# Gates by tanh, the group norm's root as a power on GpSimd, copies and norms on two engines each, and a new order of all items

**Profile.** One profiled execution on the slowest core, in us unless ns is written; L12 is line 12 of the kernel. 1 busy time (PEld: TensorE's weight loads), 2 busy tenths in 40 slices (PEclk: granted clock), 3 DMA queues, 4 the chain that ended last, 5 costly groups with the idle time before them and its releaser, 6 DMA issues. The chain is left out here.

```text
span 268.4 us, 6267 instructions
## 1 busy us (share of the span) xinstructions
PE 246.8 (92%) x2069; PEld 179.7 (67%) x2069; DVE 194.1 (72%) x518; ACT 161.0 (60%) x654; POOL 86.3 (32%) x182
## 2 busy tenths in 40 slices
PE   8889999999999999999787768999999999999990
PEld 4445666757665776575474545767789788888990
DVE  2788999999999999999999999975684720020213
ACT  4799888889899767988711151354246724184120
POOL 0260024106145713353826564245303110000124
PEclk9999999999999999999999999999999999999998
DMA  6992000000000071000000000000000000000011
GB/s 157 374 302 96 2 1 4 0 2 2 4 2 0 4 266 50 0 4 0 2 1 2 0 2 1 1 2 0 2 2 1 0 2 0 0 0 2 1 39 39
DMA packets 4382, 9.22 MB, mean 34 GB/s; under 512 B 728, under 2 KB 2815, under 8 KB 4223
## 3 DMA queue, kind: packets, MB, share of 16 engines
q1 hardware_dynamic: 4350, 8.83, 9.6%
HBM read 8.30 MB, written 0.52 MB: 33 GB/s over the span
## 5 line engine op out<-in xcount | busy, mean ns | idle before, releaser
L583 ACT ACTIVATE probs<-ps,nmax 128x128 f32<-128x128 f32 x256 | 91.1, 399 | 10.9 <-DVE nmax L696 10.7
L583 ACT ACTIVATION_READ_ACCUMULATOR probs<-ps,nmax 128x1 f32 x256 | 60.3, 238 | 0.0
L1179 PE MATMUL ps<-hid,wh 128*128 128x256 f32 x256 | 57.0, 380 | 0.1
L543 POOL TENSOR_TENSOR rstd<-vpe,mhalf 128x2 f32<-128x2 f32 x24 | 16.8, 702 | 115.0 <-DVE vpe L817 115.0
L1179 PEld LDWEIGHTS ps<-hid,wh 128*128 128x128 f32 x256 | 48.1, 190 | 7.6 <-issue 1.2
L696 DVE TENSOR_REDUCE nmax<-ps 128x4 f32<-128x512 f32 x64 | 41.9, 679 | 3.7 <-PE ps L974 3.5
L983 PE MATMUL ps<-ident,probs 128*128 128x128 f32 x256 | 37.1, 277 | 0.4
L983 PEld LDWEIGHTS ps<-ident,probs 128*128 128x128 f32 x256 | 29.2, 141 | 10.6 <-issue 4.0
L674 ACT ACTIVATE hid<-ps,cols 128x256 f32<-128x256 f32 x32 | 13.2, 472 | 29.4 <-PE ps L1179 29.3
L974 PE MATMUL ps<-bd,statT 32*128 32x512 f32 x192 | 27.4, 639 | 1.2 <-DVE weightsT L718 0.7
L993 PE MATMUL ps<-weightsT,vpad 128*32 128x128 f32 x768 | 25.1, 275 | 0.6 <-DVE weightsT L711 0.5
(11 more groups left out here) (140 smaller groups left out, 397.8 us busy)
## 6 DMA issues: line engine op xcount, KB each, us to landing
wh<-in_wh SPq DMA_DIRECT2D x1, 2048.0 KB, 7.7
rows<-in_rows SPq DMA_DIRECT2D x1, 576.0 KB, 5.2
X<-in_X SPq DMA_DIRECT2D x1, 512.0 KB, 5.7
ctxT<-in_ctxT SPq DMA_DIRECT2D x1, 512.0 KB, 6.5
wh<-in_maskI SPq DMA_DIRECT2D x1, 512.0 KB, 7.4
gT<-in_gT SPq DMA_DIRECT2D x1, 512.0 KB, 8.0
wi<-in_wi SPq DMA_DIRECT2D x1, 512.0 KB, 6.6
out<-X SPq DMA_DIRECT2D x4, 128.0 KB, 1.7
```

The source lines that it names most:

```text
L543: pool.tensor_tensor(rstd[:, m, 2 * j:2 * j + 2], vpe[:, m, 2 * j:2 * j + 2], mhalf[:, :].broadcast_to([128, 2]), ALU.pow).then_inc(rstd_r ...
L583: last = act.activation(p, scores_ps(n, i)[:, S * h:S * (h + 1)], ACT.Exp, bias=nmax[:, u % (2 * GROUPS), h:h + 1], accum_out=rowsum[:, n ...
L1179: last = pe.matmul(bank[:, 2 * S * half:2 * S * (half + 1)], wh[:, layer - 1, c, o:o + 128], hid[layer - 1][:, j % 2, c, :], start=(c == 0 ...
```

**Old kernel.**

| | before |
|---|---|
| median of 3 runs | 270.03 us |
| profiled execution | 270.19 us |
| its span in the trace | 268.4 us |
| TensorE matmul busy | 246.8 us (92%) |
| VectorE busy | 194.1 us (72%) |
| ScalarE busy | 161.0 us (60%) |
| GpSimd busy | 86.3 us (32%) |

**Reference program.**

```python
def _layernorm(x): ...                       # mean and variance over the last axis, eps 1e-5
# x, ctx: 8 x 128 x 128 float32; 16 heads of 8
x = _layernorm(x + causal_softmax_attention(x) @ Wo.T + bo)              # A0
x = _layernorm(x + masked_softmax_attention(x, ctx, ctx) * group_prob)   # A1, out projection after
x = _layernorm(x + x @ base_w.T + 2 * top2_of_8_low_rank_experts(x))     # norm 2
x = _layernorm(x + matmul(fsmn_memory(matmul(x, W1) + bias1), W2) + bias2)
# retention (RET)
sim = einsum('bhnd,bhsd->bhns', xpos(q), xpos(k)) * decay_mask
ret = einsum('bhns,bhsd->bhnd', sim, v)
ret = (ret - ret.mean(-1)) / sqrt(ret.var(-1) + 1e-5)
x = _layernorm(x + (ret * silu(x @ g_w.T + g_b)) @ out_w.T + out_b)
# feed-forward, 128 -> 512 -> 512 -> 512 -> 128
h = silu(x @ w1.T * s1) * (x @ w2.T * s2)
h = gelu(h @ h1.T * s_h1); h = gelu(h @ h2.T * s_h2)
x = _layernorm(x + h @ w3.T * s3)
```

**Change tried.** The order of all items on all engines is written anew, and the last steps of the softmax attention and the first of retention change places. Nine of the plain copies of transposed weights go from VectorE to ScalarE, and nine of the norm applications from GpSimd to VectorE. The masks and the squares of retention go from VectorE to GpSimd. Both gates, silu(v), become v/2 * (1 + tanh(v/2)): ScalarE takes the tanh; in retention ScalarE writes v too and GpSimd does the products, in the feed-forward VectorE does one more product. The root of the group norm was a 128x256 square root on ScalarE and a reciprocal on VectorE; it becomes one value for each row and head, a 128x32 power on GpSimd, which is spread to 8 columns each and transposed by TensorE. The sum with the bias is written to Z itself, so the buffer XB goes; the second half of the keys has a buffer of its own, and the big weights wait for other things before they are loaded.

```diff
-STEPS = [(A0, 0), (A0, 1), (A0, 2), (A1, 0), (A0, 3), (A1, 1), (A1, 2), (A1, 3), (RET, 0), (RET, 1), (RET, 2), (RET, 3)]
+STEPS = [(A0, 0), (A0, 1), (A1, 0), (A0, 2), (A1, 1), (A0, 3), (A1, 2), (RET, 0), (A1, 3), (RET, 1), (RET, 2), (RET, 3)]
...
+        tanhs = sb("tanhs", [128, 2, 2 * S])
+        vs = sb("vs", [128, 2, 2 * H])
+        rs = sb("rs", [128, 2, H])
+        rsx = sb("rsx", [128, 2, H, DH])
...
+        takers = {engine: [op[1:] for op in sequence(engine, "copy", "decay")] for engine in wT}
+        assert all(line == sorted(line) for line in takers.values()) and sorted(sum(takers.values(), [])) == units
+
+        def weights_taken(n, i):
+
+            return next((wT[engine], line.index((n, i)) + 1) for engine, line in takers.items() if (n, i) in line)
+
+        def wait_weights(engine, n):
+
+            for taker, line in takers.items():
+                last = [k for k, unit in enumerate(line) if unit[0] == n]
+                if last:
+                    engine.wait_ge(wT[taker], last[-1] + 1)
...
+                    pool.tensor_tensor(Z[:, 2 * j:2 * j + 2, :], X[:, 2 * j:2 * j + 2, :], bcast(row(bias), 2), ALU.add).then_inc(xb_ready, 1)
+                elif kind == "masks":
+                    pool.wait_ge(ld["maskI"], 16)
+                    pool.tensor_scalar(maskHi[:, :, :], maskI[:, :, :], -1.0, MASK_HI, ALU.add, ALU.mult)
+                    pool.tensor_scalar(maskLo[:, :, :], maskI[:, :, :], -1.0, MASK_LO, ALU.add, ALU.mult).then_inc(masks, 1)
                 elif kind == "square":
                     j, = arg
-                    pool.wait_ge(cen_ready, j + 1)
+                    pool.wait_ge(out_taken, NO[RET, 2 * j + 1] + 1)
+                    if j:
+                        wait_misc(pool, ("spread", j - 1))
+                    pool.tensor_tensor(sq[:, :], cen[:, j % 2, :], cen[:, j % 2, :], ALU.mult).then_inc(cen_ready, 1)
+                elif kind == "cs":
+
+                    j, = arg
                     pool.wait_ge(silu_ready, j + 1)
+                    pool.tensor_scalar(tanhs[:, j % 2, :], tanhs[:, j % 2, :], 1.0, 1.0, ALU.add, ALU.mult).then_inc(gate1_ready, 1)
+                    pool.wait_ge(gate1_ready, j + 1)
+                    pool.tensor_tensor(pair(silu, j), tanhs[:, j % 2, :], pair(silu, j), ALU.mult).then_inc(gate2_ready, 1)
+                    pool.wait_ge(gate2_ready, j + 1)
+                    pool.wait_ge(out_taken, NO[RET, 2 * j + 1] + 1)
                     if j >= 2:
                         pool.wait_ge(rg_ready, j - 1)
                     pool.tensor_tensor(cs[:, j % 2, :], cen[:, j % 2, :], pair(silu, j), ALU.mult).then_inc(cs_ready, 1)
+                elif kind == "root":
+                    j, = arg
+                    pool.wait_ge(spread_ready, j + 1)
+                    if j:
+                        pool.wait_ge(rsx_ready, j)
+                    pool.tensor_tensor(rs[:, :, :].rearrange("p e h -> p (e h)"), vs[:, j % 2, :], mhalf[:, :].broadcast_to([128, 2 * H]),
+                                       ALU.pow).then_inc(rs_ready, 1)
+                    pool.wait_ge(rs_ready, j + 1)
+                    if j:
+                        wait_misc(pool, ("rgT", j - 1))
+                    for e in range(2):
+                        last = pool.tensor_copy(rsx[:, e, :, :], inner(rs[:, e, :], DH))
+                    last.then_inc(rsx_ready, 1)
...
+            def take_weights(n, i):
+                bank = ready(("T", n, i))
+                if n >= 2:
+                    wait_misc(act, ("PV", n - 2))
+                act.copy(weightsT[:, unit_no(n, i) % RING, :, :], bank.rearrange("p (h q) -> p h q", h=HG)).then_inc(wT["ACT"], 1)
...
-                    act.activation(pair(silu, j), bank[:, 0:2 * S], ACT.Silu, bias=col("gb")).then_inc(silu_ready, 1)
-                elif kind == "spread":
-                    j, = arg
-                    bank = ready(op)
-                    act.wait_ge(eps_ready, 1)
-                    if j:
-                        act.wait_ge(rg_ready, j)
-                    act.activation(sd[:, :], bank[:, 0:2 * S], ACT.Sqrt, bias=epsc[:, :]).then_inc(sd_ready, 1)
+                    act.wait_ge(consts, 1)
+                    if j >= 2:
+                        act.wait_ge(gate2_ready, j - 1)
+                    act.activation(pair(silu, j), bank[:, 0:2 * S], ACT.Identity, bias=col("gb"))
+                    act.activation(tanhs[:, j % 2, :], bank[:, 0:2 * S], ACT.Tanh, bias=halves[:, 0:1], scale=0.5).then_inc(silu_ready, 1)
                 elif kind == "ff":
                     j, layer, m = arg
                     bank = ready(op)
                     if layer == 0:
                         if KT * j + m >= 2:
                             act.wait_ge(hid_ready[0], KT * j + m - 1)
-                        act.activation(gateA[:, m % 2, :], bank[:, 0:2 * S], ACT.Silu, scale=col("s1", m)).then_inc(gateA_ready, 1)
+                        act.activation(gateA[:, m % 2, :], bank[:, 0:2 * S], ACT.Tanh, scale=halves[:, 1 + m:2 + m]).then_inc(gateA_ready, 1)
...
+            dve.tensor_scalar(halves[:, 0:1], col("gb"), 0.5, None, ALU.mult)
+            link(dve.tensor_scalar(halves[:, 1:1 + KT], cols[:, COLS["s1"]:COLS["s1"] + KT], 0.5, None, ALU.mult))
+            dve.tensor_tensor(halves[:, 1 + KT:], halves[:, 1:1 + KT], cols[:, COLS["s2"]:COLS["s2"] + KT], ALU.mult).then_inc(consts, 1)
...
-                elif kind == "square":
-                    j, = arg
-                    dve.wait_ge(out_taken, NO[RET, 2 * j + 1] + 1)
-                    if j:
-                        wait_misc(dve, ("spread", j - 1))
-                    dve.tensor_tensor(sq[:, :], cen[:, j % 2, :], cen[:, j % 2, :], ALU.mult).then_inc(cen_ready, 1)
+                elif kind == "apply":
+                    n, j = arg
+                    m = n if n < 5 else 0
+                    dve.wait_ge(rstd_ready, rstd_no(n, j) + 1)
+                    for b in (2 * j, 2 * j + 1):
+                        last = dve.tensor_scalar(X[:, b, :], Z[:, b, :], nmean[:, m, b:b + 1], rstd[:, m, b:b + 1], ALU.add, ALU.mult)
+                    last.then_inc(x_ready["DVE"], 1)
                 elif kind == "spread":
-                    j, = arg
-                    dve.wait_ge(sd_ready, j + 1)
-                    link(dve.reciprocal(rsd[:, :], sd[:, :]))
+
+                    j, = arg
+                    bank = ready(op)
+                    if j >= 2:
+                        dve.wait_ge(rs_ready, j - 1)
+                    dve.tensor_scalar(vs[:, j % 2, :], bank[:, 0:2 * H], EPS, 4.0, ALU.add, ALU.mult).then_inc(spread_ready, 1)
+                elif kind == "rg":
+                    j, = arg
+                    bank = ready(("rgT", j))
                     dve.wait_ge(cs_ready, j + 1)
                     if j:
                         wait_misc(dve, ("retY", j - 1))
-                    dve.tensor_tensor(rg[:, :], cs[:, j % 2, :], rsd[:, :], ALU.mult).then_inc(rg_ready, 1)
+                    dve.tensor_tensor(rg[:, :], bank[:, 0:2 * S], cs[:, j % 2, :], ALU.mult).then_inc(rg_ready, 1)
...
-                    dve.scalar_tensor_tensor(hid[0][:, j % 2, m, :], bank[:, 2 * S:4 * S], col("s2", m),
-                                             gateA[:, m % 2, :], ALU.mult, ALU.mult).then_inc(hid_ready[0], 1)
+
+                    if KT * j + m:
+                        dve.wait_ge(hid_ready[0], KT * j + m)
+                    dve.scalar_tensor_tensor(gated1[:, :], gateA[:, m % 2, :], 1.0, bank[:, 0:2 * S],
+                                             ALU.add, ALU.mult).then_inc(gated1_ready, 1)
+                    dve.wait_ge(gated1_ready, KT * j + m + 1)
+                    dve.scalar_tensor_tensor(hid[0][:, j % 2, m, :], bank[:, 2 * S:4 * S], halves[:, 1 + KT + m:2 + KT + m],
+                                             gated1[:, :], ALU.mult, ALU.mult).then_inc(hid_ready[0], 1)
...
-                    pe.matmul(bank[:, 0:2 * S], mats[:, 0, :], sq[:, :], start=True, stop=True).then_inc(done, 1)
+                    for e in range(2):
+                        last = pe.matmul(bank[:, H * e:H * (e + 1)], sq[:, S * e:S * (e + 1)], mats[:, 0, 0:128:DH], start=True, stop=True)
+                    last.then_inc(done, 1)
+                elif kind == "rgT":
+                    j, = arg
+                    bank, done = use(op)
+                    pe.wait_ge(rsx_ready, j + 1)
+                    for e in range(2):
+                        last = pe.transpose(bank[:, S * e:S * (e + 1)], rsx[:, e, :, :].rearrange("p h d -> p (h d)"), ident[:, :])
+                    last.then_inc(done, 1)
```

More of the change, by code:

```diff
@@ L61 @@
     "PE": (
[21 rows of a table removed]
[22 rows of a table added]
     ),
     "ACT": (
[13 rows of a table removed]
[13 rows of a table added]
     ),
     "DVE": (
[26 rows of a table removed]
[26 rows of a table added]
     ),
     "POOL": (
[10 rows of a table removed]
[10 rows of a table added]
     ),
     "SP": (
```

(138 more changed lines are left out.)

**Forecast.** Prediction: TensorE limits from about 180 us; ahead of it VectorE is full and TensorE waits in 140:180. 270.0 - 4.5 (140:180) - 3.0 (nine copies) = 262.5 us, likely 256.5 to 269.5; chance of faster 0.82.

**After the run.** New time over old: 0.9959, so close to no change.

| | before | after |
|---|---|---|
| median | 269.9 us (4 runs) | 268.76 us (268.71 to 268.85, 4 runs) |
| ratio, 95% interval | | 0.9959 (0.9943 to 0.9974) |
| span in the trace | 268.4 us | 267.0 us |
| TensorE busy | 246.8 us | 248.4 us |
| VectorE busy | 194.1 us | 193.2 us |

The kernel is 0.4% faster, 1.1 us where 7.5 were forecast; the time lies near the slow end of the range that was given (256.5 to 269.5). First the windows of the kernel after, against the earlier trace rows: busy us (instructions) of TensorE, its weight loads, VectorE, ScalarE and GpSimd, then TensorE's clock, DMA share, GB/s.

The account below looks back on a forecast made before the run.

Parts of the forecast that it names:

- 4.5 us from 140:180: In 140:180, 4.5 of TensorE's 7.8 us idle time was to be won by a lighter VectorE and the new order.
- 3 us from the full part: Where VectorE and TensorE are both full (as in 40:60), nine copies leaving VectorE were to win about 3 us more.
- nothing after: From about 180 us TensorE is the limit and the change shortens no hidden-layer matmuls there, so no gain was counted.
- Most table changes of ScalarE go: In retention and feed-forward, Silu and root leave ScalarE, so most table changes go; no time was given for this.
- The power lengthens the retention chain by some 2 us a pair: GpSimd's 32-column power and the new transpose add some 2 us per pair, with hidden-layer work for TensorE to put beside it.
- at worst it takes 11 us and the kernel 278: If GpSimd's power grows with columns: 11 us a pair, norms and last retention pairs late, about 278 us; slower had chance 0.14.
- The operations and the order taken as one sum: Whole kernel: 4.5 us for lighter VectorE and new order together, plus 3.0 us for copies, taken from 270.0 us.

**Why the prediction was right in direction and wrong in size.**

The main cause of the outcome: from about 176 to about 213 us the time is set by a chain through the last pairs, not by the amount of TensorE work. The chain is pair 3's norm 3 (the last one ahead of retention, counted from 0), its retention queries, their layout by head on GpSimd, its scores and their product with the decay mask on VectorE, then pair 1's retention output and norm. Only then does the feed-forward of the other pairs fill TensorE (20.00 of 20 us busy in 220:240 and in 240:260). The change got TensorE 6.6 us of work ahead of the old kernel by 180 us, but that was work of pair 0's hidden layers: the transposes of pair 3's norm 3 start at 180.08 us instead of 176.09, and 10.8 us of the work that used to cover this chain are spent before them. TensorE then stood idle for 4.0 us in 180:220, where it had stood 0.12, and had 1.5 us more to do. The kernel went from 269.9 to 268.76 us.

The number that shows it: with 2.6 us of matmuls taken out just ahead of pair 3's transposes, they started 0.48 us earlier, TensorE waited 2.38 us for the norm, and the median was 270.53 us, no better; the best of those runs, the one without a fallen clock, took 268.24, 0.5 us under the change. And with nine copies put back on VectorE the product ahead of pair 3's norm came 4.2 us later and the whole kernel ended 4.2 us later.

Set against the forecast's sum (4.5 us from 140:180, 3 us from the full part, nothing after), TensorE's idle time changed by -5.6 us in 140:180, +0.6 in 20:120, -1.1 in 0:20, -0.4 in 120:140, +3.9 in 180:220 and -0.2 after that, and its work grew by 1.5 us: before rounding, 1.4 us less in all, the difference of the spans.

- **A lighter VectorE and the new order take 4.5 us of TensorE's idle time in 140:180.** Right in direction, and somewhat low: it fell by 5.6 us (7.83 to 2.20). How it splits between the two isn't shown, but the operations alone did not bring it: with them in the old order, and the power placed where its input was ready, TensorE was busy 13.63 us in 140:160, against 15.08 before and 18.03 after.
- **"Nothing after it": TensorE is full from 180 us, so what is won ahead of it is won in full.** This is the step that failed most. That TensorE was full in the profile before did not make its work the limit: it had 14.4 us of pair 0's hidden layers to put beside a chain that was there all the same. Idle time moved from 140:180 into 180:220, 3.9 us of it. Holding such a piece back did not help either: with 3.6 us of it and pair 0's output product moved to later places, the waits of 1.17 us for the product with the decay mask and 1.04 us for the norm became 1.90 us for pair 3's queries by head and 1.53 us for a hidden product, and the kernel took 270.89 us. The eight new transposes took 1.6 us of TensorE, for which the sum had no term.
- **Nine copies off VectorE bring 3 us in the full part.** This term failed too. TensorE was busy 98.26 of the 100 us in 20:120 before, so 1.7 us was all that could be won there; that VectorE was full beside it did not make it the limit. After the change TensorE was busy 97.69 us: the stretch lost 0.6 us. The copies matter only within the new order: put back there they cost about 4 us (273.04 us; 1.5 points of ratio).
- **Most table changes of ScalarE go.** They went from 17 to 2, and this is worth more than the forecast gave it, which had no term for it: with both gates as Silu in the new order the loads were 14 and the kernel took 271.92 us, near 2.7 us more, though VectorE had 5.8 us less work. The trace has one load for gelu and none back to tanh after it. The Trainium skill ("ScalarE: Activation LUTs", section "Table sets: the hidden batching unit") has exp and tanh in one set and exp and sqrt in two. The trace agrees: the changed kernel has no load between its exponentials and its first tanh, and the kernel before has one, at 154.37 us, ahead of its first square root. The Trainium skill ("ScalarE: Activation LUTs", section "What ACT_TABLE_LOAD costs") gives 1283 ns for the load instruction, which is what each took here.
- **The power lengthens the retention chain by some 2 us a pair; at worst it takes 11 us and the kernel 278.** The 128x32 power took 5.42 us, with 0.17 us ahead of it, 0.53 us to spread it and 0.41 us of transposes, in place of a square root of 0.47 us and a reciprocal of 1.74 us: an estimate of 4.3 us more a pair. The 2 us was too little, the 11 us too much. What it cost depended on the order: with a multiply in its place the time changed by 0.08 us in the new order (268.68 us; 0.7 us by the ratios, within the noise), and by 10.0 us in the old order (283.14 against 293.12). So the new order is what the power is hidden by.
- **The operations and the order taken as one sum.** They can't be added. The new operations in the old order took 293.12 us with the power placed where its input is ready, and 300.02 with it placed just behind the gate's products. The forecast had a slower side for the power, and none for an order that doesn't fit.

Still open: which order would turn the 6.6 us into time; why pair 3's norm 3 comes later, as the new order puts 7.2 us of pair 0's hidden layers ahead of it (two pieces of 3.62 us, at 158.18 and 164.83 us) and pair 3's masked attention behind pair 0's retention, and neither was put back alone; whether a change of the old order alone, with the old operations, would be faster or slower (not tried); and how much of the 13 us in the old order without the power is a norm or square that waits on GpSimd, and how much the clock, whose grant was 0.83 in 160:180 there.

**What to carry to other kernels.**

A gain can't be larger than the idle time that the limiting engine has in that stretch: look that up before a term goes into the sum. A full engine in the last part of a profile isn't proof that its work is the limit: look whether the pieces that fill it are free to run at any time, and whether a chain runs beside them. Before an idle stretch is counted as a gain, follow the last item that must pass through it, here pair 3, and see if that one gets earlier; take away some filling work as a test. Where an order was written for one set of durations, price a new operation within an order written for it; in the old one it can look far dearer than it is.

**What the runs showed of the hardware that was not expected.**

- A power on GpSimd takes 0.70 us for 128x2 and 5.42 us for 128x32, so an estimate of 157 ns for each further column ((5.42 - 0.70) / 30), where a multiply of the same 128x32 takes 0.24 us.
- Tanh between exponentials and gelus cost no table load: 2 loads in the whole kernel, one at the start and one at the first gelu.
- With 2.6 us of matmuls left out, a wait of 2.38 us on TensorE, in a stretch with few other gaps, was followed by a granted clock of 0.83 over 20 us, where the changed kernel, without this wait, had 1.00. Runs of that kernel spread over 3.7 us (268.24 to 271.98) with mean clocks from 0.996 to 0.980; but the kernel before, run beside it, spread over 2.2 us as well (269.61 to 271.83), with 0.998 to 0.985, so not all of the spread comes from this wait. The Trainium skill ("TensorE: Matmul & The Clock Gate", section "What's actually happening") has the clock passed in full or by half; the trace agrees, with scores of 2.09 us beside 1.14 us.
